# Whole-tile scores in two banks, shared banks for transposes and side pieces, and reordered ends, in a decoder kernel of 32 attention units

### Which function is being tuned?

```python
x = layernorm(x + attn(x, w_qkv, w_o))          # 16 heads of 128, rotary, causal window of 64 keys
x = layernorm(x + xattn(x, ctx, Wq, bq, Wk, bk))  # softmax(q(ctx) k(ctx)^T) mixes the 256 features of x
x = layernorm(x + ffn(x, weight, gate_w, A_w, B_w))  # dense + 16 * LoRA of the top 2 of 8 experts
# x: (4, 256, 256) f32, ctx: (4, 256, 128) f32; attention:
valid = (j > i - 64) & (j <= i)
att = softmax(where(valid, q @ k.T / sqrt(128), -inf))
y = (att @ v) @ w_o.T
```

### Which lines change?

- The scores of queries 128 to 255 are one matmul of 192 keys (128 x 192) in place of two of 64 rows and 128 keys side by side; each sequence has a bank, and a signal, of its own. The mask takes three VectorE operations for each sequence, one of 128 rows and two of 64, in place of two of 128.
- The transposes go to the attend's bank, and the side pieces to the values' bank; a side piece stands after the projections of a unit, and is copied out at the end of ScalarE's unit.
- In the last two units the transposes stand before the output product, and ScalarE copies them before the values.
- At the start ScalarE issues the first weight load and rounds the second half of x; eleven 128-column matmuls of constants stand before the first projection, whose passes are reordered; the context's biases are added after the second weight piece.
- In the tail the norms of tiles 4 to 7 are made in pairs on GpSimd, VectorE's gate ranks come after all four norm sums, and ScalarE applies the last norm of tile 6. The feed-forward weights are centred by GpSimd from a copy of the means.

```diff
+        means = gates_sb[:, 0:3, :].rearrange("p a n -> p (a n)")[:, 0:FW]
...
-        bank_s, bank_t = bank("bank_s"), bank("bank_t")
+        bank_s = [bank("bank_s0"), bank("bank_s1")]
         bank_y = [bank("bank_y0"), bank("bank_y1")]
-        proj_bank = [bank_y[0], bank_y[1], bank_o, bank_t]
...
+        bank_mix = {0: bank_v, 2: bank_v}
+        bank_a = {0: bank_v, 2: bank_v, 4: bank_q, 5: bank_s[0], 6: bank_o, 7: bank_s[1]}
+        bank_b = {0: bank_v, 2: bank_q, 4: bank_y[0], 5: bank_v, 6: bank_y[1], 7: bank_k}
...
-            load_qk(0)
...
-                                      (T5, x3_done_act, 6), (T6, x3_done, 1), (T7, x3_done, 2)):
+                                      (T5, x3_done_act, 6), (T6, x3_done_act, 7), (T7, x3_done, 1)):
...
+            def keep_busy():
+
+                pe.wait_ge(zeroed, 1)
+                for _ in range(11):
+                    pe.matmul(bank_v[:, 0:P], average[:, :], average[:, :], start=True, stop=True)
+
             def first_projections():
+                pe.wait_ge(hi_done[0], 1)
                 for k in range(KT):
-                    pe.wait_ge(hi_done[0], 1)
-                    pe.wait_ge(xhi_done, k + 1)
-                    for what, dst in enumerate((bank_q, bank_k)):
-                        pe.matmul(dst[:, :], qk_hi[:, 0, what, k, :], x_hi[:, k, tokens(0)],
-                                  start=(k == 0), stop=False)
-                for k in range(KT):
-                    pe.wait_ge(xlo_done, k + 1)
-                    for what, dst in enumerate((bank_q, bank_k)):
-                        pe.matmul(dst[:, :], qk_hi[:, 0, what, k, :], x_lo[:, k, tokens(0)], start=False, stop=False)
+                    for x, done in ((x_hi, xhi_done), (x_lo, xlo_done)):
+                        pe.wait_ge(done, k + 1)
+                        for what, dst in enumerate((bank_q, bank_k)):
+                            pe.matmul(dst[:, :], qk_hi[:, 0, what, k, :], x[:, k, tokens(0)],
+                                      start=(k == 0 and x is x_hi), stop=False)
...
                 pe.wait_ge(q_rotated, u + 1)
                 pe.wait_ge(k_rotated, u + 1)
                 wait(pe, masked_done, 2 * u)
                 q, k = qr[:, u % 2, :], kr[:, u % 2, :]
                 for b in range(2):
                     o = b * SEQ
-                    pe.matmul(bank_s[:, o:o + S0], q[:, o:o + P], k[:, o:o + P], start=True, stop=True,
+                    pe.matmul(bank_s[b][:, 0:S0], q[:, o:o + P], k[:, o:o + P], start=True, stop=True,
                               skip_group_check=True)
-                for b in range(2):
-                    o = b * SEQ
-                    third, fourth = o + P, o + P + WINDOW
-                    near = k[:, o + WINDOW:o + P + WINDOW].rearrange("p (a n) -> p a n", a=2)[:, ::-1, :]
-                    pe.matmul(bank_s[0:WINDOW, o + S0:o + SW], q[:, third:fourth], near,
-                              start=True, stop=True, skip_group_check=True)
-                    mm = pe.matmul(bank_s[WINDOW:P, o + S0:o + SW], q[:, fourth:o + SEQ], k[:, third:o + SEQ],
+                    mm = pe.matmul(bank_s[b][:, S0:SW + WINDOW], q[:, o + P:o + SEQ], k[:, o + WINDOW:o + SEQ],
                                    start=True, stop=True, skip_group_check=True)
-                mm.then_inc(scores_ready, 1)
+                    mm.then_inc(scores_ready, 1)
 
             def transposes(u):
                 pe.wait_ge(probs_done, u + 1)
-                wait(pe, t_copied, u)
+                wait(pe, head_done, u)
                 for b in range(2):
                     p, o = probs[:, u % 2, b, :], b * SEQ
-                    pe.transpose(bank_t[:, o:o + P], p[:, S0:SW], ident)
-                    mm = pe.transpose(bank_t[:, o + P:o + SEQ], p[:, 0:S0], ident)
+                    pe.transpose(bank_o[:, o:o + P], p[:, S0:SW], ident)
+                    mm = pe.transpose(bank_o[:, o + P:o + SEQ], p[:, 0:S0], ident)
...
 
-                wait(pe, head_done, p - 1)
+                pe.wait_ge(v_copied, p + 1)
                 if p < BATCH:
                     cross_energy(p)
...
             pe.wait_ge(mask_in, 32)
             for p in range(UNITS):
                 scores(p)
+                if p >= 1:
+                    bank_v_free(p - 1)
                 v_project(p)
+                if p + 2 >= UNITS:
+                    transposes(p - 1)
                 if p >= 4:
                     out_project(p - 4)
-                between(p)
-                if p >= 1:
+                if 1 <= p < UNITS - 2:
                     transposes(p - 1)
                 if p + 2 < UNITS:
                     q_project(p + 2)
                     k_project(p + 2)
-                bank_o_free(p)
+                if p < UNITS - 1:
+                    between(p)
                 if p >= 1:
                     attend(p - 1)
 
+            between(UNITS - 1)
             out_project(UNITS - 4)
...
@@ -640,16 +642,26 @@
                 rotate(u, k_ready, k_rotated, bank_k, 2).then_inc(k_scaled, 1)
 
             def mask_and_max(u):
-                dve.wait_ge(scores_ready, u + 1)
+
+                def block(rows, b, o, cols, scored):
+                    return dve.tensor_tensor_reduce(cols(masked[rows, b, o:o + S0]), scored,
+                                                    cols(mask[rows, o:o + S0]), -SCALE, 3e38, ALU.add, ALU.min,
+                                                    nmin[rows, b, o // S0:o // S0 + 1])
+
+                def whole(cols):
+                    return cols
+
+                def halves(cols):
+                    return cols.rearrange("p (a n) -> p a n", a=2)
+
+                low, high = slice(0, WINDOW), slice(WINDOW, P)
                 wait(dve, exp_done, u)
                 for b in range(2):
+                    dve.wait_ge(scores_ready, 2 * u + b + 1)
                     dve.memset(carrier[0:1, 2 * u + b:2 * u + b + 1], 0.0)
-                    for c in range(2):
-                        o = b * SEQ + c * S0
-                        last = dve.tensor_tensor_reduce(masked[:, b, c * S0:(c + 1) * S0], bank_s[:, o:o + S0],
-                                                        mask[:, c * S0:(c + 1) * S0], -SCALE, 3e38, ALU.add, ALU.min,
-                                                        nmin[:, b, c:c + 1])
-                    last.then_inc(masked_done, 1)
+                    block(slice(0, P), b, 0, whole, bank_s[b][:, 0:S0])
+                    block(low, b, S0, halves, halves(bank_s[b][low, S0:SW])[:, ::-1, :])
+                    block(high, b, S0, whole, bank_s[b][high, S0 + WINDOW:SW + WINDOW]).then_inc(masked_done, 1)
 
             def invert_sums(u):
                 dve.wait_ge(exp_done, u + 1)
...
@@ -675,9 +687,9 @@
                 last.then_inc(energy_done, 1)
 
             def split_x_first():
-                for k in range(KT):
-                    dve.wait_ge(xT_in[k], 16)
-                    dve.tensor_copy(x_hi[:, k, 0:PAIR], x_first[:, k, :]).then_inc(xhi_done, 1)
+
+                dve.wait_ge(xT_in[0], 16)
+                dve.tensor_copy(x_hi[:, 0, 0:PAIR], x_first[:, 0, :]).then_inc(xhi_done, 1)
...
                 dve.wait_ge(ln_rstd[2], end(part))
                 dve.tensor_scalar(acc[:, i, :], summed, moments[:, 2, i, 0:1], rstd[:, 2, i:i + 1],
                                   ALU.subtract, ALU.mult).then_inc(done, 1)
-
-            def centre_weights():
-
-                dve.wait_ge(mean_ready, 1)
-                dve.tensor_tensor(ffn_w[:, :, :], ffn_w[:, :, :],
-                                  bank_o[:, 0:FW].unsqueeze(1).to_broadcast([P, KT, FW]),
-                                  ALU.subtract).then_inc(centred, 1)
 
             steps = 0
 
...
             ln1_sums(T7)
-            ln2_sums(T4)
-            ln2_sums(T5)
-            ranked_45 = gate_ranks(T45)
-            ln2_sums(T6)
-            ln2_sums(T7)
-            gate_weights(T45, ranked_45)
+            for part in (T4, T5, T6, T7):
+                ln2_sums(part)
+            gate_weights(T45, gate_ranks(T45))
             gate_weights(T67, gate_ranks(T67))
             for part in (T4, T5, T6, T7):
                 last_ln3_sums(part)
-            norm_apply(T6, bank_b[6][:, 0:DM], x3_done)
             norm_apply(T7, bank_b[7][:, 0:DM], x3_done)
 
         @block.scalar
...
+                act.wait_ge(mean_ready, 1)
+                act.activation(means, bank_v[:, 0:FW], ACT.Copy).then_inc(mean_copied, 1)
 
             def norm_apply(part, summed, done):
                 act.wait_ge(ln_shift, end(part))
...
                 if p == 29:
                     gate_exps(B1)
 
+            act.dma_start(stage[:, 0, :], w_qk[0, :, 0:PIECE]).then_inc(piece_in[0], 16)
             act.wait_ge(warmed, 1)
             act.activation(warm[:, 0:1], warm[:, 1:2], ACT.Exp)
             weight_high(0)
-            add_bias(0)
-            add_bias(1)
+            act.wait_ge(xT_in[1], 16)
```

(94 more changed lines are left out.)

### Where does the old version spend its time?

The page is one execution under the profiler, slowest core; times in us unless marked ns, Lnnn a source line. Parts: engine busy times, 40 slices in busy tenths (PEclk is TensorE's granted clock), DMA queues, the critical chain, the costliest instruction groups (busy, mean ns, idle before and its releaser), DMA issues.

```text
span 330.6 us, 6429 instructions
## 1 busy us (share of the span) xinstructions
PE 310.0 (94%) x2116; PEld 274.6 (83%) x2116; DVE 223.2 (68%) x722; ACT 209.2 (63%) x669; POOL 158.1 (48%) x161
## 2 busy tenths in 40 slices
PE   2899899999999999999999999999999999879982
PEld 1587779999999999999989989998898999769871
DVE  3568567877878786666667857678673758821664
ACT  2446866888686866667666675657466776662452
POOL 2186666677666555555544334454342464300424
PEclk9999999999999999999999999999999999999997
DMA  6343221142332121110000101110100100000001
GB/s 223 118 130 127 64 63 65 63 126 75 116 139 65 53 71 39 35 61 35 31 17 19 34 32 34 32 35 33 34 25 9 33 33 3 0 2 0 2 33 63
DMA packets 9808, 17.95 MB, mean 54 GB/s; under 512 B 1200, under 2 KB 2480, under 8 KB 9648
## 3 DMA queue, kind: packets, MB, share of 16 engines
q1 hardware_dynamic: 9776, 17.54, 16.6%
HBM read 16.49 MB, written 1.05 MB: 53 GB/s over the span
## 4 chain that ended last, share of the span: by engine, by line
PE 82%; DVE 7%; ACT 4%; issue 3%; POOL 2%; DMA 1%; SPq 0%; POOLq 0%; DVEq 0%; ACTq 0%
PE bank_v L278 14%; PE bank_q L278 13%; PE bank_y L278 13%; PE bank_k L278 11%; PE bank_o L370 6%; PE bank_s L347 5%; PE bank_o L372 4%; PE bank_s L341 4%; PE bank_t L359 2%; PE bank_t L358 2%; ACT probs L910 2%; DMA rope<-x_T_dram 1%; DVE rope L633 1%; DVE rope L634 1%; PE bank_o L444 1%
## 5 line engine op out<-in xcount | busy, mean ns | idle before, releaser
L1108 POOL TENSOR_TENSOR qk_lo<-stage,qk_hi 128x512 fp32r<-128x512 f32 x32 | 41.1, 1283 | 122.7 <-ACT qk_hi L874 122.7
L910 ACT ACTIVATE probs<-masked,nmin 128x128 f32<-128x128 f32 x128 | 49.9, 391 | 55.6 <-DVE nmin L649 48.3
L632 DVE TENSOR_TENSOR rope<-bank_q,cosT 128x512 f32<-128x512 f32 x32 | 22.1, 692 | 47.3 <-PE bank_q L278 45.3
L1124 POOL TENSOR_TENSOR kr<-rope 128x512 f32<-128x512 f32 x32 | 41.6, 1300 | 7.7 <-DVE rope L634 7.7
L1124 POOL TENSOR_TENSOR qr<-rope 128x512 f32<-128x512 f32 x32 | 41.2, 1288 | 6.4 <-DVE rope L634 6.4
L920 ACT ACTIVATE probs<-probs,rinv 128x128 f32<-128x128 f32 x128 | 40.6, 389 | 0.5 <-DVE rinv L656 0.5
L900 ACT ACTIVATE head_hi<-bank_o 128x512 fp32r<-128x512 f32 x32 | 19.1, 597 | 32.5 <-PE bank_o L372 32.4
L278 PE MATMUL bank_v<-v_hi,x_hi 128*128 128x256 f32 x128 | 39.4, 308 | 0.0
L278 PE MATMUL bank_y<-o_hi,head_hi 128*128 128x256 f32 x128 | 36.6, 286 | 0.0
L278 PE MATMUL bank_v<-v_hi,x_lo 128*128 128x256 f32 x128 | 36.3, 284 | 0.0
L278 PE MATMUL bank_y<-o_hi,head_lo 128*128 128x256 f32 x128 | 36.3, 283 | 0.0
(11 more groups left out here) (191 smaller groups left out, 876.7 us busy)
## 6 DMA issues: line engine op xcount, KB each, us to landing
stage<-w_qk_dram SPq DMA_DIRECT2D x32, 256.0 KB, 2.8
stage<-w_v_dram SPq DMA_DIRECT2D x8, 256.0 KB, 2.8
stage<-w_o_dram SPq DMA_DIRECT2D x8, 256.0 KB, 2.8
acc<-x_nat_dram SPq DMA_DIRECT2D x1, 1024.0 KB, 4.8
rope<-x_T_dram SPq DMA_DIRECT2D x2, 256.0 KB, 4.0
acc<-ctx_T_dram SPq DMA_DIRECT2D x1, 512.0 KB, 5.1
acc<-x_T_dram SPq DMA_DIRECT2D x1, 512.0 KB, 5.1
out_dram<-acc SPq DMA_DIRECT2D x2, 256.0 KB, 2.5
```

What stands on the lines that cost most here:

```text
L632: dve.tensor_tensor(both(rope[:, n, :]), both(src[:, :]), table(cosT[:, :]), ALU.mult)
L910: last = act.activation(probs[:, u % 2, b, o], masked[:, b, o], ACT.Exp, bias=nmin[:, b, c:c + 1], scale=-1.0, accum_out=rsum[:, 2 * b + c ...
L1108: pool.tensor_tensor(qk_part(qk_lo, u), staged(u % 2), qk_part(qk_hi, u).bitcast(F32), ALU.subtract).then_inc(lo_done[u % 2], 1)
L1124: pool.tensor_tensor(dst[:, u % 2, :], rope[:, n, :], rope[:, n + 1, :], ALU.add).then_inc(rotated, 1)
```

### How fast was the old version?

| | |
|---|---|
| time, median of 3 | 333.13 us |
| the profiled execution: its own time, its span | 332.75 us, 330.6 us |
| granted TensorE clock | 0.993 |
| PE busy | 310.0 us (94%), 2116 matmul records |
| DVE / ACT / POOL busy | 223.2 (68%) / 209.2 (63%) / 158.1 us (48%) |
| share of PE in the chain that ended last | 82% |
| PE waits that the trace lists, together | 14.5 us, of which 5.9 us before the first matmul |

### What was predicted before the run?

TensorE was taken to set the pace through the 32 units. Gains of 4.5 (scores), 2.8 (last two units), 3.5 (start) and 2.0 (tail) sum to 12.8, so 333.1 becomes 320.3, taken as 320.8 us, range 316.5 to 325.5.

### Did it help?

Change in run time: +0.57%.

The changed kernel takes 334.92 us (median of 5, 334.74 to 335.95) against 333.13 us (5 runs, 332.58 to 333.64) beside it: a ratio of 1.0057, 95% interval 1.0043 to 1.0072. It is slower by 0.6%, where 320.8 us was forecast.

The account below looks back on a forecast made before the run.

Parts of the forecast that it names:

- the third mask operation: In each unit's mask, the added operation costs VectorE some 0.4 us, in slack, so nothing was added to the forecast time.
- a gain of 4.5 us was forecast for the middle: Old scores and first value pass take 1.35 us, new ones 1.21: 0.14 us less in each of 32 units.
- only TensorE's own issue time counts in a middle unit: Through the 32 units TensorE sets the pace without idle time in a middle unit; it waits for others at the ends.
- transposing earlier takes most of both waits in the last two units: Attends of 29 and 30 wait 2.15 and 1.46 us; earlier transposes and copies ahead of the values save 2.8 us.
- the first scores come 3.5 us earlier: At the start, earlier loads, filler matmuls and new order bring first scores from 19.14 to about 15.5 us; least sure.
- pairs on GpSimd save 2.0 us in the tail: Four GpSimd pieces of about 1 us become two, and VectorE ranks the first pair where it waited: 2.0 us less.
- The route to "slower" that was named: ScalarE copies side pieces late, TensorE waits 0.9 us in 16 units, start gives nothing: 338.2 us; slower given 0.03.

### Why the change made the kernel slower

**The main cause.** The wide score block cannot be masked by one VectorE operation, since rows 0 to 63 and 64 to 127 need different keys. Three operations for each sequence in place of two lengthen the mask from 0.85 to 1.79 us a unit. That is inside a ring, a chain of steps that leads back to its own start one unit later, and TensorE waits in it: query projection, six rotary products, mask, the head's remainder (`head_lo`, what rounding leaves of the attend's result, made by VectorE), and, after it, the transposes and the next projections. The ring took 7.97 of the 8.39 us of a unit before and takes 8.93 us now. With two whole masks for each sequence in place of three, which leaves out the right keys for rows 64 to 127 of the second block but takes nothing else back, the changed kernel took 321.37 us instead of 334.92. The mask thus costs 13.6 us, more than the 12.3 us that the whole change was to gain; without it the kernel would be 11.6 us faster than before, and near the forecast 320.8 us.

**The step that failed, in size and in place: the forecast priced the third mask operation at some 0.4 us of VectorE a unit and put it in slack, so that it added nothing to the sum.** The size was off: it is 0.94 us, as two more operations at 0.21 us each make 0.42, and changes of the first row make the rest. With three masks on whole rows the mask took 1.27 us and the kernel 325.06 us, so of the 13.6 us some 3.7 are the count and 9.9 the 64-row form. Even at the price that was forecast it was not free, as those 3.7 us show. And there was no such slack: VectorE was 68% busy, but its free time stood in two places of the unit, 0.74 us before the reciprocal (waiting for the exponentials) and 1.67 us before the rotary products (waiting for the projection), both inside waits on others. What counts is the time between the end of the remainder and the transposes, 158.06 to 158.63 in the trace of before, less 0.15 for the signal: 0.42 us. The wide scores themselves shorten TensorE's unit to 8.25 us and so leave 0.28 of it. The ring now costs 8.93 - 8.25 = 0.68 us in plain units and 0.23 in those with a side piece, and where a gain of 4.5 us was forecast for the middle, it lost 5.6.

**That only TensorE's own issue time counts in a middle unit** was true of the kernel before, by 0.42 us, and is not of the one after. TensorE's own time did fall as forecast. The wide scores with two masks took 321.37 us and the old 64-row scores with two masks, all else equal, 325.45: 4.1 us, where 4.5 were forecast.

The Trainium skill, TensorEngine Tiling (Array Packing), Key Properties, says that changing the tiling mode drains TensorE. The trace of before agrees: the old scores start at eight times, four for 128-row passes and four for pairs of 64-row passes side by side. At 0.11 us each, and with one value pass of 0.12, that would be 1.0 us; it took 1.35, some 0.35 us more.

**That transposing earlier takes most of both waits in the last two units, 2.8 us:** the wait was moved, not removed. The attends' waits of 2.15 and 1.46 us became 0.22 and 0.21, but the transposes, now in the attend's bank, waited 1.94 and 0.83 us for the remainder behind the mask, and 0.41 us for the remainder behind the attend of unit 30. The stretch from the scores of unit 30 to the tail's first transposes grew by 0.3 us. With two whole masks it fell by 1.6 us, so the term was also too large by 1.2 us: the mechanism is right, and the shared bank eats a part, as 1.00 and 0.41 us of these waits stay even then. In the page before, these waits show as TensorE busy for less than 90% in the two slices from 281 to 298 us, and the last slice, from 322 us, shows 20 to 30%.

**That the first scores come 3.5 us earlier:** right, 4.0 us (19.14 to 15.13), of which 0.9 us went back before unit 1, where the query projection of unit 2 waits 0.9 us for the remainder of its weights. The granted clock reads 1.00 throughout the start in both traces; what shows the level is the distance of the 512-column passes. Before, TensorE was idle until 5.86 us, and its twelve projection passes up to 11.57 us stood 0.43 us apart or more, the 1.2 GHz level. After, 22 filler passes run from 1.07 us, and the projections from 5.89 us on stand 0.23 us apart, near the 2.4 GHz level. (The passes of the context's projection that follow, plain f32, stand 0.43 us apart in the kernel after too, with passes at 0.23 ahead of them, so for them that distance is no sign of the lower level.) The twelve passes took 5.71 us before and 3.39 after, 2.3 of the 4.0 us; they began 0.3 us earlier, and the other 1.4 us are saved between them and the first scores, 0.9 of it the wait that now stands behind those scores. That the fillers raised the clock is read from the trace; no run left them out.

**That pairs on GpSimd save 2.0 us in the tail:** 0.6 us. From the first GpSimd piece of the last norm to the last normalising it was 3.95 us and is 3.06, a gain of 0.9 instead of 2: a power for two columns takes 0.70 us, not the 0.57 of one, and both shifts of the first pair (0.51 us) stand ahead of the second. Before that, 0.35 us is gained where VectorE's earlier ranks had been counted on for more. Then 0.6 us is lost at the very end: tile 6's result is now the last to be ready (329.91 us), and its store stands ahead of tile 7's in one queue, so that two stores follow the last result where one did.

**The route to "slower" that was named**, ScalarE coming late with the copies of the side pieces, did not occur: TensorE's waits in the kernel after name no such copy ahead of the value products, and 10.3 us of them are for VectorE's remainder. Slower came by a route that the forecast did not name.

### What carries over to other kernels?

Before an engine's added work is called free, find the ring that it stands in (who waits for its next result, and what that releases) and read the time to spare at the one place where the ring meets the bottleneck; its busy share says nothing of that. Replacing two matmuls by one is not paid by TensorE alone: the consumer of the new layout may need more operations, here 0.13 us won for 0.94 us of mask. When a wait is taken away by moving a piece to another bank, look at what now waits for the bank that it moved to.

### What did the runs show of the hardware?

A VectorE mask-and-reduce of 64 rows takes as long as one of 128 (0.28 against 0.29 us, 128 columns): fewer rows save nothing, one operation more costs 0.21 us. And a change of the first row costs extra. Whole operations start 0.21 us apart. After an operation on rows 0 to 63, the one on rows 64 to 127 starts 0.29 us later, at the end of the accumulator read in front of it (157.80 + 0.07, next start 157.88, in the kernel after). After the one on the upper rows the next long operation starts 0.33 us later, and 0.43 with a one-element memset on the first row between them, which costs nothing among whole operations. In all this is 0.52 us for four such operations in a unit. In the kernel, masks in this form took 9.9 us more than as many on whole rows.

The Trainium skill, VectorE: DVE Perf Modes, in "Two Vector instructions with no wait between them", gives a model in which an instruction whose operands start in another quadrant (a group of 32 partitions) than the last ones is held until every earlier Vector instruction has finished. The trace agrees with it at each of the places named.
